# Key and query stacks by selection matmuls in place of a DRAM bounce

## What was changed

The stacks now have 2x64 rows: head 0 of a pair on rows 0 to 63 and head 1 on rows 64 to 127, each with key parts high, high, (a row of ones at 32) and low at rows 0, 16 and 48. The maxima go to rows 32 and 96, and are transposed to just those rows, so that one row copy on ScalarE and one on VectorE places a group.

Every stack of both layers is built by selection matmuls from `Kp` and `Qp` and evicted from PSUM. The DRAM tensors `key_parts` and `query_parts`, their stores, loads and the zero fill are gone. The constants and the order of layer 0's and layer 1's ramp (pieces first, then what TensorE does after each):

```diff
-MROWS = STACK + GH
+HALF = P // 2
+MROW = 2 * HD
...
-LEAD = 4
+LEAD = (8, 4)
...
-KSEL_BANKS = (1, 4)
-SEL_BANKS = (2, 3)
+KS_BANKS = ((1, 4, 2, 4, 2, 4, 2, 4), (3, 2, 3, 2, 6, 7, 6, 7))
+QS_BANKS = ((3, 3, 3, 3), (3, 2, 3, 2))
+KS_ON = ("adaaaaaa", "aaaaaaaa")
+QS_ODD_ON = ("daaa", "daaa")
...
+        PER_STEP = ((1, 1, 1, 2, 1, 2, 2, 2, 2, 2), (2,) * 10)
+
+        def pieces(layer, s):
+
+            lo = PIECES + LEAD[layer] + sum(PER_STEP[layer][:s])
+            return [piece(q) for q in range(lo, lo + sum(PER_STEP[layer][s:s + 1]))]
...
+        W2_STEPS, W_STEP = (3, 4, 5, 6), 8
+
+
+        RAMP = ({1: [("keys", 0)], 3: [("keys", 1)], 4: [("queries", 1), ("stack", 2)], 5: [("stack", 3)],
+                 6: [("values", 0)], 7: [("values", 1)], 9: [("stack", 4), ("queries", 2)], 10: [("stack", 5)],
+                 11: [("values", 2), ("values", 3)], 12: [("stack", 6)], 13: [("queries", 3)], 14: [("stack", 7)]},
+                {1: [("queries", 1)], 3: [("queries", 2)], 5: [("queries", 3)], 6: [("idle", 1)], 7: [("idle", 2)],
+                 9: [("idle", 2)], 10: [("idle", 2)]})
```

SyncE (the stores and loads of both layers are removed; `w1f` and `ident4` move here from ScalarE's queue):

```diff
-            def store_keys(layer, o):
-
-                sp.wait_ge(k_lo, KT * layer + o + 1)
-                first = 2 * ZC if layer == 0 and o == 0 else 0
-                sp.dma_start(k_d.rearrange("(h k p) t -> k p h t", p=P, k=KT)[o, first:P],
-                             raw(Kp[first:P, :, o, :])).then_inc(k_stored[o], DMA)
...
-            store_keys(0, 0)
-            store_queries(0, 0)
-            load_stack(0, 0)
-            store_queries(0, 1)
-            load_queries(0, 0)
-            store_keys(0, 1)
-            load_queries(0, 1)
-            load_stack(0, 1)
...
+            sp.dma_start(w1f[:, :].rearrange("p (k h) -> p k h", k=KT), w1q_d).then_inc(ld["w1f"], DMA)
             sp.dma_start(w2f[:, :].rearrange("p (k o) -> p k o", k=HT), w2q_d).then_inc(ld["w2f"], DMA)
+            sp.dma_start(ident4[:, :], ident4_d).then_inc(ld["ident4"], DMA)
...
-                store_keys(1, o)
-                load_stack(1, o)
-            for o in range(KT):
-                store_queries(1, o)
-                load_queries(1, o)
```

GpSimd (selection matrices, and zeros for the maxima's columns):

```diff
+            def select(dst, part, offsets, s):
+
+                blocks = ident[:, :].rearrange("p (b e d) -> p b e d", e=2, d=HD)
+                rows = dst[:, part, :, :].rearrange("p b (e r) -> p b e r", e=2)
+                for r in offsets:
+                    gp.tensor_scalar(rows[:, :, :, r:r + HD], blocks, 1.0, 0.0, ALU.mult, ALU.add).then_inc(s, 1)
...
+            gp.memset(mneg[:, :, :, :, :], 0.0).then_inc(m_zeros, 1)
...
+            select(ksel, 0, (0, HD), ksel_set)
+            select(ksel, 1, (3 * HD,), ksel_set)
+            select(qsel, 0, (0, 3 * HD), qsel_set)
+            select(qsel, 1, (HD,), qsel_set)
+            gp.tensor_tensor(krow[:, :], ident[:, MROW:MROW + 1], ident[:, HALF + MROW:HALF + MROW + 1],
+                             ALU.add).then_inc(krow_set, 1)
```

ScalarE (evictions, maxima, the order in layer 0's ramp, the start, and layer 1's stacks in the feed-forward part; `weight_sums` keeps only the first matrix):

```diff
-            def place_maxima(layer, g, pr):
+            def key_stack(layer, p):
+
+                act.wait_ge(ks_full, PAIRS * layer + p + 1)
+                A.activation(KS[:, p, :], PS[:, KS_BANKS[layer][p], :], ACT.Identity, bias=krow[:, 0:1]).then_inc(ks_act, 1)
+
+            def query_stack(layer, g):
+
+                act.wait_ge(qs_full, GROUPS * layer + g + 1)
+                for e in range(1 + (QS_ODD_ON[layer][g] == "a")):
+                    rows = slice(HALF * e, HALF * (e + 1))
+                    copy(QS[rows, GH * g + e:GH * (g + 1):2, :],
+                         PS[rows, QS_BANKS[layer][g], :].rearrange("p (a t) -> p a t", a=2), qs_act)
+
+            def place_maxima(layer, g):
 
                 act.wait_ge(mt_full, GROUPS * layer + g + 1)
-                for j in (2 * pr, 2 * pr + 1):
-                    copy(QS[STACK:MROWS, GH * g + j, :], PS[0:GH, MT_BANKS[g], 0:TQ], m_placed, scale=ident[0:GH, j:j + 1])
+                copy(QS[MROW:MROW + 1, GH * g:GH * (g + 1):2, :],
+                     PS[MROW:MROW + 1, MT_BANKS[g], :].rearrange("p (a t) -> p a t", a=2), m_act)
 
             def exp_scores(layer, g, tt, pr):
                 T = STEPS * layer + NT * g + tt
...
+                    keys(0, 1)
+                    query_stack(0, 1)
+                    for p in (2, 3):
+                        key_stack(0, p)
+                    values(0)
+                    key_stack(0, 4)
+                    query_stack(0, 2)
+                    place_maxima(0, 0)
+                    key_stack(0, 5)
+                    values(1)
+                    key_stack(0, 6)
+                    query_stack(0, 3)
+                    key_stack(0, 7)
+                    weight_sums()
+                else:
+                    for g in range(1, GROUPS):
+                        query_stack(1, g)
+                    place_maxima(1, 0)
...
-                    if layer == 0 and s in W2_STEPS:
-                        weight_sums(1, W2_STEPS.index(s))
...
+            load_table(ACT.Exp)
+            act.wait_ge(idle_set, 1)
+            copy(QS[0:HALF, 1::2, :], idle[0:HALF, :].bitcast(F32).unsqueeze(1).to_broadcast([HALF, PAIRS, TQ]), q_zeros)
+            for t in range(QT):
+                columns(0, t, xnT, xt_read)
+            keys(0, 0)
+            for o in range(KT):
+                queries(0, o)
+            act.wait_ge(krow_set, 1)
+            key_stack(0, 0)
+            query_stack(0, 0)
             act.wait_ge(ld["gates"], DMA)
             A.activation(tg[:, :], tg[:, :], ACT.Tanh).then_inc(tanh_done, 1)
-            act.wait_ge(ld["ident"], DMA)
             copy(identb[:, :], ident[:, :], identb_done)
-            act.wait_ge(magic_set, 1)
-            load_table(ACT.Exp)
...
                 keys(1, o)
+            for p in range(4):
+                key_stack(1, p)
...
+            for p in (4, 5):
+                key_stack(1, p)
...
+            for p in (6, 7):
+                key_stack(1, p)
```

VectorE (one key stack, the odd query stacks of group 0, row copies of the maxima, and the sums of the second weight matrix):

```diff
+            def key_stack(layer, p):
+
+                dve.wait_ge(ks_full, PAIRS * layer + p + 1)
+                V.tensor_scalar(KS[:, p, :], PS[:, KS_BANKS[layer][p], :], krow[:, 0:1], None, ALU.add).then_inc(ks_dve, 1)
+
+            def query_stack(layer, g):
+
+                dve.wait_ge(qs_full, GROUPS * layer + g + 1)
+                V.tensor_copy(QS[HALF:P, GH * g + 1:GH * (g + 1):2, :],
+                              PS[HALF:P, QS_BANKS[layer][g], :].rearrange("p (a t) -> p a t", a=2)).then_inc(qs_dve, 1)
...
-            def place_maxima(layer):
-
-                dve.wait_ge(mt_full, GROUPS * (layer + 1))
-                for j in range(GH):
-                    V.tensor_scalar(QS[STACK:MROWS, GH * (GROUPS - 1) + j, :], PS[0:GH, MT_BANKS[GROUPS - 1], 0:TQ],
-                                    ident[0:GH, j:j + 1], None, ALU.mult).then_inc(m_placed, 1)
+            def place_maxima(layer, g):
+
+                dve.wait_ge(mt_full, GROUPS * layer + g + 1)
+                row = HALF + MROW
+                V.tensor_copy(QS[row:row + 1, GH * g + 1:GH * (g + 1):2, :],
...
-                for q, p in enumerate(RAMP_PIECES):
+                for q, p in enumerate(ramp_pieces(layer)):
                     maximum(layer, *p)
-                    if layer == 0 and q == 3:
+                    if layer == 0 and q == 5:
                         keys(0, 1)
+                    if q == PIECES + 2:
+                        place_maxima(layer, 0)
                 for s in range(STEPS):
...
+                    if tt == NT - 1 and g < GROUPS - 1:
+                        place_maxima(layer, g + 1)
+                    if layer == 0 and s in W2_STEPS:
+                        weight_sums(W2_STEPS.index(s))
...
+            def weight_sums(part):
+
+                size = HT * D // len(W2_STEPS)
+                dve.wait_ge(ld["w2f"], DMA)
+                V.tensor_reduce(wsum[:, 1 + part:2 + part], w2f[:, part * size:(part + 1) * size], AX.X, ALU.add,
+                                apply_absolute_value=True).then_inc(w2abs, 1)
```

TensorE (the two stack functions, the transposes of the maxima, and where layer 1's stacks stand):

```diff
+            def key_stack(layer, p):
+
+                o, b = divmod(p, PAIRS // KT)
+                bank = KS_BANKS[layer][p]
+                if p == 0 and layer == 0:
+                    pe.wait_ge(ksel_set, 3)
+                pe.wait_ge(k_lo, KT * layer + o + 1)
+                if layer == 0 and bank == KS_BANKS[0][1] and p > 1:
+                    wait_key_stack(pe, 0, p - 2)
+                if layer == 0 and bank == KS_BANKS[0][2] and p > 2:
+                    wait_key_stack(pe, 0, p - 2)
+                if layer == 1 and p % 4 > 1:
+                    wait_key_stack(pe, 1, p - 2)
+                if layer == 1 and p in (4, 5):
+                    pe.wait_ge(v_read, 4)
                 for part in range(2):
-                    last = mm(PS[0:STACK, KSEL_BANKS[pr], :], ksel[:, part, pr, :], Kp[:, part, 0, :],
-                              start=(part == 0), stop=(part == 1))
-                last.then_inc(kg_full, 1)
```

(163 more changed lines are left out.)

135 lines of the change are left out of this document (45 added, 90 removed).

## What the kernel has to compute

```python
scores = jnp.einsum('bhsd,bhtd->bhst', q * scale, k)
probs = jax.nn.softmax(scores, axis=-1)
y = jnp.einsum('bhst,bhtd->bhsd', probs, v)
...
x = x + jnp.tanh(g_xattn[0]) * _L0_xattn_ref(_layernorm(x, axis=-1), ctx_1024, L0_xattn_Wq, L0_xattn_Wkv, L0_xattn_Wc)
x = x + jnp.tanh(g_ffn[0]) * _L0_ffn_ref(_layernorm(x, axis=-1), L0_ffn_w1, L0_ffn_w2)
x = x + jnp.tanh(g_xattn[1]) * _L1_xattn_ref(_layernorm(x, axis=-1), ctx_1024, ctx_1024, ...)
x = x + jnp.tanh(g_ffn[1]) * _L1_ffn_ref(_layernorm(x, axis=-1), ...)
```

## The kernel as it stood

| what | value |
|---|---|
| time, median of 3 runs (lowest to highest) | 167.62 us (165.49 to 169.65) |
| time of the profiled execution | 166.24 us |
| its span on the slowest core | 164.6 us |
| TensorE matmul, busy | 145.5 us, 88%, 829 instructions |
| VectorE, busy | 93.0 us, 56%, 212 instructions |
| ScalarE, busy | 73.4 us, 45%, 155 instructions |
| GpSimd, busy | 38.3 us, 23%, 37 instructions |
| chain that ended last: TensorE / DMA | 58% / 21% of the span |
| VectorE maxima (line 616) | 64 x 686 ns, 41.7 us |

### Its profile

The page is one execution under the profiler, slowest core; times in us unless marked ns, Lnnn a source line. Parts: engine busy times, 40 slices in busy tenths (PEclk is TensorE's granted clock), DMA queues, the critical chain, the costliest instruction groups (busy, mean ns, idle before and its releaser), DMA issues.

```text
span 164.6 us, 2966 instructions; the slowest of 8 cores (156.8 to 164.6 us)
## 1 busy us (share of the span) xinstructions
PE 145.5 (88%) x829; PEld 82.5 (50%) x829; DVE 93.0 (56%) x212; ACT 73.4 (45%) x155; POOL 38.3 (23%) x37
## 2 busy tenths in 40 slices
PE   5678997739999999999978896879999899999993
PEld 2136663323545444674454543434455455479792
DVE  1405876605478857699852396745478523523662
ACT  0055625606769784307621303746358660121820
POOL 3295000000000099200001079999100000100000
PEclk9999999975599999999999999985599999999999
DMA  4898588999981000039450133700000000000002
GB/s 123 221 382 137 157 271 206 211 327 399 329 219 45 0 0 4 0 135 280 116 110 0 37 114 94 192 1 4 0 2 0 4 0 0 0 4 2 0 0 68
DMA packets 10184, 17.26 MB, mean 105 GB/s; under 512 B 1240, under 2 KB 5784, under 8 KB 9656
## 3 DMA queue, kind: packets, MB, share of 16 engines
q1 hardware_dynamic: 8568, 14.55, 31.3%
q10 hardware_dynamic: 1600, 2.51, 5.2%
HBM read 13.19 MB, written 3.87 MB: 104 GB/s over the span
## 4 chain that ended last, share of the span: by engine, by line
PE 58%; DMA 21%; DVE 5%; SPq 5%; issue 5%; ACT 2%; ACTq 1%; POOL 0%; DVEq 0%; POOLq 0%
PE PS L967 10%; PE PS L954 10%; PE PS L849 8%; PE PS L929 7%; DMA KS<-key_parts 5%; DMA key_parts<-Kp 5%; DMA tg<-gates 5%; DMA query_parts<-Qp 4%; PE PS L1179 4%; DMA QS<-query_parts 3%; SPq L243 3%; PE PS L1210 2%; PE PS L878 2%; PE PS L1070 2%; PE PS L978 2%
## 5 line engine op out<-in xcount | busy, mean ns | idle before, releaser
L616 DVE TENSOR_REDUCE mneg<-PS 128x1 f32<-128x512 f32 x64 | 41.7, 686 | 21.2 <-PE PS L929 20.8
L929 PE MATMUL PS<-KS,QS 96*128 96x512 f32 x64 | 31.9, 518 | 8.2 <-DMA QS<-query_parts 3.9
L849 PE MATMUL PS<-idle 128*128 128x512 bf16 x105 | 28.6, 402 | 1.9 <-DVE idle L553 1.9
L954 PE MATMUL PS<-QS,KS 100*128 100x512 f32 x64 | 27.9, 482 | 1.0 <-DVE QS L623 0.6
L929 PEld LDWEIGHTS PS<-KS,QS 96*128 96x128 f32 x64 | 13.7, 215 | 15.9 <-issue 13.4
L417 ACT ACTIVATE prob<-PS 128x512 f32<-128x512 f32 x32 | 17.6, 602 | 6.2 <-PE PS L954 6.0
L954 PEld LDWEIGHTS PS<-QS,KS 100*128 100x128 f32 x64 | 13.0, 216 | 12.6 <-issue 11.2
L370 ACT ACTIVATE QS<-PS,ident_s 4x256 fp32r<-4x256 f32 x24 | 9.2, 451 | 22.5 <-PE PS L939 22.5
L417 ACT ACTIVATE hid<-PS 128x512 f32<-128x512 f32 x32 | 17.2, 607 | 2.6 <-PE PS L954 2.5
L849 PEld LDWEIGHTS PS<-idle 128*128 128x128 bf16 x105 | 10.0, 102 | 13.9 <-issue 6.4
L292 POOL TENSOR_TENSOR rs<-rs,mhalf 128x2 f32<-128x2 f32 x4 | 2.8, 698 | 50.6 <-DVE rs L567 50.6
(11 more groups left out here) (157 smaller groups left out, 213.8 us busy)
## 6 DMA issues: line engine op xcount, KB each, us to landing
KS<-key_parts SPq DMA_DIRECT2D x9, 256.0 KB, 4.8
W<-ffn_w SPq DMA_DIRECT2D x2, 1024.0 KB, 13.6
key_parts<-Kp SPq DMA_DIRECT2D x3, 512.0 KB, 4.8
QS<-query_parts SPq DMA_DIRECT2D x4, 384.0 KB, 5.1
w1f<-ffn_w ACTq DMA_DIRECT2D x1, 1024.0 KB, 9.4
w2f<-ffn_w SPq DMA_DIRECT2D x1, 1024.0 KB, 10.2
query_parts<-Qp SPq DMA_DIRECT2D x6, 128.0 KB
QS<-query_parts SPq DMA_DIRECT2D x4, 192.0 KB, 3.0
```

The costliest lines, as they stand in the source:

```text
L616: V.tensor_reduce(mneg[:, g % 2, qt, j:j + 1], PS[:, s1_bank(PIECES * g + QT * j + qt)[0], :], AX.X, ALU.max, negate=True).then_inc(s1_rea ...
L849: mm(PS[:, bank, 0:cols], idle[:, 0:P], idle[:, 0:cols], start=True, stop=True)
L929: mm(PS[:, bank, :], QS[0:STACK, GH * g + j, qt * P:(qt + 1) * P], KS[0:STACK, 2 * g + j // 2, :], start=True, stop=True).then_inc(s1_full, 1)
L954: mm(PS[:, S2_BANKS[i % len(S2_BANKS)], :], KS[0:MROWS, 2 * g + pr, tt * P:(tt + 1) * P], QS[0:MROWS, GH * g + 2 * pr:GH * g + 2 * pr + 2, ...
```

## A guess before measuring

TensorE's stops for the DRAM bounce and the half clock after them bound the kernel: 3.8 + 3.4 + 4.6 + 5.6 = 17.4 us, less 6 given back, 11.4 off 167.6, so 156 us, range 151 to 161.

## Measured

The edit saved 3.6% of the run time.

The changed kernel takes 160.5 us (median of 4, 160.35 to 160.72) against 167.45 before: a ratio of 0.9637, 95% interval 0.9531 to 0.9744. Ratios compare fast executions alone, since some executions, the profiled one of before among them, run in a slower state with a lower clock on one die; so a ratio is not the quotient of the two medians. The profiled execution of after took 160.72 us, with a span of 159.2 us on its slowest core, core 1, as before.

A forecast was written before the change was run, and what follows sets the result against it.

The forecast's parts named there:

- What bounds the kernel: Both attention layers: TensorE stops for the DRAM bounce, then runs near half clock; ceiling of removing it 17.4 us.
- The clock's size: Stretches after the two stops, at 0.55 and 0.57 clock: 4.6 and 5.6 us lost against 8.3 matmuls per us.
- The waits: TensorE idle for bounced stacks: 3.8 us in layer 0, 3.4 us from 90 to 108 us in layer 1.
- What is given back: New on-chip work in both layers was to return 6 us of the 17.4 us ceiling.
- The parts of it: Given back: layer 0's ramp 3.5 us, layer 1's key stacks 1.5, query projections, row copies and W2 sums 1.
- The feed-forward part: Layer 1's key stacks replace dummy matmuls there, with eight ScalarE evictions between its copies: about 1.5 us given back.
- Layer 0's stacks: Layer 0's ramp: six more key stacks, three query stacks, sixteen maxima before the first exponentials: 3.5 us given back.
- The way to the other side: Added selections and evictions, some 14 us of ScalarE, open gaps, clock falls again, gain gone: about 169 us.

## Afterwards

### Why the prediction was off

It forecast 156 us, 11.4 us off; 6.95 us came off (167.45 to 160.5 us). The direction was right, and the clock as the main cost; the sizes of the gains and of what is given back were not.

- **What bounds the kernel: in each attention layer TensorE stands waiting for stacks that come back from DRAM, and the half clock after these two stops costs time.** Right, and it is the main cause of the outcome. With the bounce kept and only dummy matmuls laid into TensorE's waits for it, the kernel of before took 161.16 us against 167.74, a ratio of 0.9624, where the change reaches 0.9637 (this is called the bridged kernel below); the granted clock was 1.00 in the stretches where it had been 0.55 and 0.57. The other way round, two stops put into the changed kernel, one in each layer, cost more when TensorE idled in them (172.77 us) than when it worked on dummies (169.87 us).
- **The clock's size, 4.6 + 5.6 = 10.2 us. This step failed.** It was read from the slowest core's rows alone, and taken as the kernel's. Core 1 is the extreme: it showed the half clock for 20.5 us over both layers' attention, the other cores for 3.4 to 17.1 us. On core 1 the bridged kernel does run 9.1 us shorter from the first score to the end (145.4 to 136.3 us); the pace of 8.3 matmuls per us was also that of another stretch, and with the 7.7 and 7.4 that the changed kernel reaches in these two stretches the sum would be 9.0 us by estimate. In the median of the cores it is 4.5 us (141.9 to 137.3), and in the time 6.6 us, since the slowest core is then another, core 7, whose first score comes at 18.5 us where core 1's came at 16.5 before. In the profiled execution of before, cores 3 to 6 kept the full clock all through layer 1's attention; the mean clock was 0.979 on cores 3 and 5, where core 1 had 0.937. Another execution of the kernel before, at 167.74 us, shows mean clocks from 0.937 to 0.979 too.
- **The waits, 3.8 + 3.4 = 7.2 us.** About right as waits: in that trace core 1 waits 1.22, 3.83, 1.20 and 1.49 us for loads of the bounce, 7.7 us in all (of the 3.4 us that TensorE idles from 90 to 108 us, not all is such a wait). The 31 dummies that bridge them last 6.7 us by an estimate of 31 x 0.215 us (six such dummies take 1.29 us in the changed kernel's chain of waits), and 0.4 to 0.6 us of waiting was left behind them at each of three places.
- **What is given back, 6 us.** Too little, and the second failed size. At a held clock the changed kernel is 2.0 us slower from the first score to the end than the one that keeps the bounce (139.3 against 137.3 us), so all 6.7 us of the waits and 2.0 more, 8.7 us by this estimate, went back. The added key stacks are 3.8 us of it: with them left out that stretch was 135.5 us, and the time 157.55 us. The other 4.9 us are a difference, not a measured cost, and their cause stays open; what the trace shows there are waits of 1.38 us for the last key stack's eviction, 0.77 us for the first exponential, which queues behind a 1.9 us weight sum on ScalarE, and 1.31 us for a row copy on VectorE, and VectorE 90% busy in the steps after the ramp (10.80 of 12 us). With the row copies moved to ScalarE the time stayed, 161.29 us.
- **The parts of it.** The feed-forward part was forecast at 1.5 us and cost 1.6 (26.06 to 27.69 us). Layer 0's stacks were forecast at 3.5 us. Its ramp, from the first score to the first exponential score, grew by 4.8 us (10.99 to 15.80 us): 2.1 us of that went when the added key stacks were left out, and the four maxima moved into it from the steps make 2.8 us by an estimate of 4 x 0.69 us. Layer 0's attention as a whole took 43.1 us against 42.2 in the bridged kernel, whose 20 dummies there last 4.3 us: by this estimate some 5.3 us were given back in layer 0, not 3.5, and in layer 1's attention in the same way (35.9 against 36.7 us, 11 dummies) some 1.7 us, not 1.
- **The way to the other side: the new selections and evictions open gaps and the clock falls again.** The gaps opened, 1.38, 0.77 and 1.31 us, but in the profiled execution the clock stayed at 1.00 in all of them on every core. The way is not closed: with TensorE's two busy stops laid in, one core of eight showed 0.50 for 3.4 us right behind the first two of these gaps.
- **What the prediction left out: the start.** Before, ScalarE's first table load waited until 9.3 to 11.5 us for the gates, ahead of its copies of the normalised input; after, it is done by 5.1 us on core 1. The first score comes at 14.9 us against 17.4 in the median, but part of that is scatter: in four other kernels with the same start it came at 15.8 to 16.2 us. On core 1, the slowest in both profiled executions, it came later, at 17.2 against 16.5 us. Put into the bridged kernel by itself, that order gave no time (161.35 us), since early cores waited 4.7 us for the bounced queries.

In the slowest core's time, which was forecast, holding the clock alone gave 6.6 us where 10.2 were put down; that is 3.6 of the 4.4 us by which the forecast missed. The waits less what is given back, forecast at 7.2 - 6 = 1.2 us, came to some 0.4 us (6.95 - 6.6), the start included. Over the median core the balance is 4.5 (clock) + 6.7 (waits) + 2.5 (start) - 8.7 = 5.0 us, and its end moved by 4.8 us (159.05 to 154.21); the 8.7 us being a remainder, this only adds up the measured totals and is no check of it.

The Trainium skill, in "TensorE: Matmul & The Clock Gate", section "Part 1: The HAM clock gate", says that TensorE's clock has two states, half and full, that half is the default and that activity releases it. The runs agree on the two levels, as stretches of 2 us away from a change show 0.50 or 1.00, and on activity, as with dummy matmuls laid into the waits the stretches that had shown 0.55 and 0.57 showed 1.00; what the default is no run here shows by itself.

### What to carry to other kernels

Where the granted clock is half after a wait, first fill the wait with dummy matmuls: here those few lines gave the same time as a rebuilt data path, and they tell the clock's price from the wait's. Read such a loss on all cores, not on the slowest one, and price a replacement at the full clock, where the new work itself costs time: here the added key stacks, 3.8 us. A change that makes a kernel's cores alike can be worth more in the slowest core's time than in the median's, here 6.95 us against 4.8.

### What the runs showed of the hardware

Stops of about the same length didn't cost every core the clock. In layer 1 of the kernel before, core 1 idled 1.20 and 1.49 us ahead of the bounced queries and then showed 0.50 from 110 to 120 us; cores 3 to 6, with 0.9 to 1.6 us at the same places, showed 1.00 throughout, and so did core 1 of the changed kernel, which idles 0.8 and 1.3 us in that ramp. Core 1's two waits, kernel before:

```profile
100.11 0.47 PE L929 MATMUL PS<-KS,QS 96*128 96x512 f32 x1 [1.20 <-DMA QS<-query_parts]
...
108.08 0.47 PE L929 MATMUL PS<-KS,QS 96*128 96x512 f32 x1 [1.49 <-DMA QS<-query_parts]
```

In the changed kernel with two busy stops of dummies laid in, every core idled 1.38 and 0.77 us among the first exponential scores of layer 0; core 7 then showed 0.50 from 32.8 to 36.2 us, and the other seven 1.00. Its stretch from 34 to 36 us (the granted clock is the third number from the end):

```profile
34.00:36.00 2.00, 2.00 (x11) 0.46 (x8) 0.27 (x1) 0.81 (x2) 0.00 (x0) 0.50 0.23 65
```

A copy of one row of 512 elements from PSUM took VectorE 0.70 us and ScalarE 0.59 us, where 64 rows took VectorE 0.69 us and 128 rows took ScalarE 0.60 us: fewer partitions saved nothing.
